# Interleaved tokenizer statistics, and a first group whose coefficients come in three pieces

### What does this kernel compute?

```python
mean = jnp.mean(x, axis=-1, keepdims=True)
var = jnp.mean(jnp.square(x - mean), axis=-1, keepdims=True)
h = (x - mean) * jax.lax.rsqrt(var + EPS) * ln_gamma + ln_beta
h = h.reshape(B, S // TOKEN_DIM, TOKEN_DIM * E)
out = jnp.einsum('bsf,fd->bsd', h, W) + b
return jax.nn.gelu(out, approximate=False)
```

### What does the change do?

One VectorE statistics instruction now reads two tokens of a tile, their values interleaved, and leaves mean and summed squares of each apart, so that a tile takes two of them in place of four, and GpSimd's coefficient routine has four instructions in place of ten. Group 0's coefficients are made in three pieces: tile 0, tile 1, and tiles 2 and 3. VectorE normalises tiles 0 and 1 of group 0 between the statistics of group 1, and tiles 2 and 3 ahead of those of group 2. The bias set-up moves from the end of VectorE's step 1 into its step 2, and group 0's bias product comes last in its accumulation, which a product with zeros opens. The core of the diff:

```diff
@@ -131,8 +132,8 @@
         tok_out = sb("tok_out", [P, NT, DX])
 
         xs = sb("xs", [P, 4 * T, TOK, D])
-        st1 = sb("st1", [P, 2, T * TOK, 6])
-        sm1 = sb("sm1", [P, 8, T * TOK])
+        st1 = sb("st1", [P, 2, T * TOK, 3])
+        sm1 = sb("sm1", [P, 2, 2, T * TOK])
         rs1 = sb("rs1", [P, 2, T * TOK])
         nm1 = sb("nm1", [P, 2, T * TOK])
         x_flat = xs[:, :, :, :].rearrange("p a j e -> p (a j e)")
@@ -238,12 +240,12 @@
             return tok_out[:, bass.ds(n, 1), 0:D].rearrange("p o d -> p (o d)")
 
 
-        SMALL1 = 9
+        SMALL1 = 3
         SMALL2 = 4
         SMALL3 = 7
         ARGMAX = 8
         ROUTE = 8
-        V_SET = 3
+        V_SET = 4
         ROWS_A = 15
         TABLE_A = 18
         TABLES = TABLE_A + 20
@@ -389,6 +391,8 @@
             pool.wait_ge(s_vb, 1)
             nc.gpsimd.memset(vb[0:64, :, :, :, DH:DH + 1], 1.0).then_inc(s_vb, 1)
             nc.gpsimd.memset(vb[64:128, :, :, :, 2 * VW - 1:2 * VW], 1.0).then_inc(s_vb, 1)
+            pool.wait_ge(s_vb, V_SET - 1)
+            nc.gpsimd.memset(zero_bf[:, :], 0.0).then_inc(s_vb, 1)
             pool.wait_ge(s_vb, V_SET)
 
             nc.gpsimd.memset(pad[:, :], 0.0).then_inc(s_padr, 1)
@@ -398,33 +402,33 @@
 
             def rstd(st, sm, n, eps, rs, nm, sem_, v0):
 
-
-                me, m2e, mo, m2o = (st[:, :, i] for i in (1, 2, 4, 5))
-                pool_ = nc.gpsimd
-                pool_.tensor_tensor(sm[:, 0, :], me, mo, ALU.subtract).then_inc(sem_, 1)
-                pool_.tensor_tensor(sm[:, 1, :], m2e, m2o, ALU.add).then_inc(sem_, 1)
-                pool_.tensor_tensor(sm[:, 4, :], me, mo, ALU.add).then_inc(sem_, 1)
+                mean, m2 = st[:, :, 1], st[:, :, 2]
+                nc.gpsimd.tensor_scalar(sm[:, 0, :], m2, 1.0 / D, eps, ALU.mult, ALU.add).then_inc(sem_, 1)
+                nc.gpsimd.tensor_scalar(sm[:, 1, :], mean, -1.0, 1.0, ALU.mult, ALU.mult).then_inc(sem_, 1)
+                after(sem_, v0 + 2)
+                nc.gpsimd.tensor_tensor(rs, sm[:, 0, :], neg_half[:, 0:n], ALU.pow).then_inc(sem_, 1)
                 after(sem_, v0 + 3)
-                pool_.tensor_tensor(sm[:, 2, :], sm[:, 0, :], sm[:, 0, :], ALU.mult).then_inc(sem_, 1)
-                pool_.tensor_scalar(sm[:, 3, :], sm[:, 1, :], 1.0 / D, eps, ALU.mult, ALU.add).then_inc(sem_, 1)
-                pool_.tensor_scalar(sm[:, 7, :], sm[:, 4, :], -0.5, 1.0, ALU.mult, ALU.mult).then_inc(sem_, 1)
-                after(sem_, v0 + 6)
-                pool_.tensor_scalar(sm[:, 5, :], sm[:, 2, :], 0.25, 0.0, ALU.mult, ALU.add).then_inc(sem_, 1)
-                after(sem_, v0 + 7)
-                pool_.tensor_tensor(sm[:, 6, :], sm[:, 5, :], sm[:, 3, :], ALU.add).then_inc(sem_, 1)
-                after(sem_, v0 + 8)
-                pool_.tensor_tensor(rs, sm[:, 6, :], neg_half[:, 0:n], ALU.pow).then_inc(sem_, 1)
-                after(sem_, v0 + 9)
-                return pool_.tensor_tensor(nm, sm[:, 7, :], rs, ALU.mult)
+                return nc.gpsimd.tensor_tensor(nm, sm[:, 1, :], rs, ALU.mult)
 
 
             def body1(u, par, runs):
                 if runs(1):
                     g, k = u - 1, (par - 1) % 2
+                    if isinstance(u, int) and u == 1:
+                        for t in range(2):
+                            c = slice(t * TOK, (t + 1) * TOK)
+                            pool.wait_ge(a_st0, t + 1)
+                            rstd(st1[:, 0, c], sm1[:, 0, :, c], TOK, EPS_TOK, rs1[:, 0, c], nm1[:, 0, c], a_sm0,
+                                 t * SMALL1).then_inc(a_c0, 1)
+                        c = slice(2 * TOK, T * TOK)
+                        pool.wait_ge(a_stats, 1)
+                        rstd(st1[:, 0, c], sm1[:, 0, :, c], 2 * TOK, EPS_TOK, rs1[:, 0, c], nm1[:, 0, c], a_small, 0
+                             ).then_inc(a_coef, 1)
+                        return
                     after(a_stats, g + 1)
                     after(a_nv, T * (g - 1))
                     after(a_na, T * (g - 1))
-                    rstd(st1[:, k], sm1, T * TOK, EPS_TOK, rs1[:, k, :], nm1[:, k, :], a_small, g * SMALL1
+                    rstd(st1[:, k], sm1[:, k], T * TOK, EPS_TOK, rs1[:, k, :], nm1[:, k, :], a_small, g * SMALL1
                          ).then_inc(a_coef, 1)
             groups(pool, body1, 1, 4, 4)
 
@@ -573,9 +577,14 @@
 
             def body1(u, par, runs):
                 g, k = u - 2, (par - 2) % 2
-                if runs(2):
+                first = isinstance(u, int) and u == 2
+                if runs(2) and not first:
                     need(act, a_coef, g + 1)
                 for t in range(T):
+                    if first and t < 2:
+                        act.wait_ge(a_c0, t + 1)
+                    if first and t == 2:
+                        act.wait_ge(a_coef, 1)
                     if runs(2):
                         slot = (par - 2) % 4 * T + t
                         for j in (2, 3):
@@ -706,23 +715,33 @@
                 mm(bank[0][:, 0:D], beta_bc[:, :], w_raw[:, j, :], start=(j == 0), stop=False)
             mm(bank[0][:, 0:D], cst[0:1, C_ONE:C_ONE + P], bias_row[:, 0, :], start=False, stop=True)
             mm(bank[1][:, 0:D], cst[0:1, C_ONE:C_ONE + P], bias_row[:, 1, :], start=True, stop=True).then_inc(s_bias_ps, 1)
-            pe.wait_ge(s_set, SET_UP)
+            pe.wait_ge(s_set, 2)
             pe.wait_ge(s_const, 7)
-
-            def bias(dst, i, last):
-                mm(dst, sel_bf[:, :], bias3[:, i:i + 1, :].to_broadcast([P, T, D]), start=True, stop=last,
-                   skip_group_check=True)
+            pe.wait_ge(s_vb, V_SET)
+
+            def bias(dst, start, stop):
+                return mm(dst, sel_bf[:, :], bias3[:, 0:1, :].to_broadcast([P, T, D]), start=start, stop=stop,
+                          skip_group_check=True)
 
 
             def product1(g, t, k):
                 n = g * T + t
+                first = isinstance(g, int) and g == 0
+                dst = bank[6 + k][:, :].rearrange("p (t d) -> p t d", t=T)
                 need(pe, a_ev, n + 1)
                 if t == 0:
                     need(pe, a_out, g - 1)
-                    bias(bank[6 + k][:, :].rearrange("p (t d) -> p t d", t=T), 0, False)
+                    if first:
+                        mm(dst, zero_bf[:, :], ident_bf[:, :].unsqueeze(1).to_broadcast([P, T, P]), start=True, stop=False,
+                           skip_group_check=True)
+                    else:
+                        bias(dst, True, False)
                 for j in range(TOK):
                     ins = mm(bank[6 + k][:, t * D:(t + 1) * D], xt[:, t % 2, j * P:(j + 1) * P], w_sc[:, j, :],
-                             start=False, stop=(j == TOK - 1 and t == T - 1), skip_group_check=True)
+                             start=False, stop=(j == TOK - 1 and t == T - 1 and not first), skip_group_check=True)
+                if first and t == T - 1:
+                    pe.wait_ge(s_set, SET_UP)
+                    ins = bias(dst, False, True)
                 ins.then_inc(a_mm, 1)
 
             def body1(u, par, runs):
@@ -1000,6 +1019,10 @@
             def body1(u, par, runs):
                 if isinstance(u, int) and u == NG:
                     token_stats(0, 0)
+                if isinstance(u, int) and u == 2:
+                    dve.wait_ge(a_coef, 1)
+                    norm_tile(0, 0, 2)
+                    norm_tile(0, 0, 3)
                 for t in range(T):
                     if runs(0):
                         slot = par * T + t
@@ -1009,24 +1032,36 @@
                             dve.wait_ge(x_in[slot], (u - par) * 4 + 16)
                         if t == 0:
                             need(dve, a_coef, u - 1)
-                        for j in range(TOK):
-                            ins = v_.bn_stats(st1[:, par % 2, t * TOK + j, :], xs[:, slot, j, :])
+                        for j in range(0, TOK, 2):
+                            c = t * TOK + j
+                            ins = v_.bn_stats(st1[:, par % 2, c:c + 2, :].rearrange("p j c -> p (j c)"),
+                                              xs[:, slot, j:j + 2, :].rearrange("p j e -> p e j"))
+                        if isinstance(u, int) and u == 0 and t < 2:
+                            ins.then_inc(a_st0, 1)
                         if t == T - 1:
                             ins.then_inc(a_stats, 1)
-                    if runs(2):
+                    if isinstance(u, int) and u == 1 and t % 2 == 0:
+                        dve.wait_ge(a_c0, t // 2 + 1)
+                        norm_tile(0, 0, t // 2)
+                    if isinstance(u, int) and u == 2:
+                        if t == 1:
+                            set_up_biases()
+                    elif runs(2):
                         g, k = u - 2, (par - 2) % 2
                         if t == 0:
                             need(dve, a_coef, g + 1)
-                        for j in (0, 1):
```

(15 more changed lines are left out.)

### Where does the old version spend its time?

One profiled execution on the slowest core, in us unless ns is written; L12 is line 12 of the kernel. 1 busy time (PEld: TensorE's weight loads), 2 busy tenths in 40 slices (PEclk: granted clock), 3 DMA queues, 4 the chain that ended last, 5 costly groups with the idle time before them and its releaser, 6 DMA issues.

```text
span 526.9 us, 14995 instructions
## 1 busy us (share of the span) xinstructions
PE 481.6 (91%) x4183; PEld 372.4 (71%) x4184; DVE 387.3 (74%) x1384; ACT 365.5 (69%) x793; POOL 363.6 (69%) x606
## 2 busy tenths in 40 slices
PE   2679999996999999999999999989789999999991
PEld 2679999983456556556565555646679999999991
DVE  6958898932678899999999999999756555555540
ACT  2679999997798778878787777764574454445540
POOL 7848888863443588888888888766777755555662
PEclk9999999998899999999999999998999999999997
DMA  9546565910000000000000000056423222222210
GB/s 314 169 127 179 177 178 167 284 39 2 1 1 2 2 12 12 23 22 22 17 22 17 17 17 22 22 150 165 119 76 103 77 73 70 69 67 64 69 57 6
DMA packets 32637, 39.95 MB, mean 76 GB/s; under 512 B 5296, under 2 KB 19250, under 8 KB 32578
## 3 DMA queue, kind: packets, MB, share of 16 engines
q1 hardware_dynamic: 27648, 30.43, 20.4%
q0 software_dynamic: 4256, 8.53, 4.8%
q10 hardware_dynamic: 674, 0.27, 0.2%
HBM read 29.88 MB, written 9.66 MB: 75 GB/s over the span
## 4 chain that ended last, share of the span: by engine, by line
PE 77%; DVE 7%; POOL 5%; issue 5%; ACT 2%; DMA 1%; SPq 0%; POOLq 0%; DVEq 0%; ACTq 0%
PE bank L843 12%; PE bank L811 12%; PE bank L799 11%; PE bank L724 7%; PE bank L904 6%; PE bank L873 6%; PE bank L737 4%; PE bank L826 3%; PE bank L917 3%; PE bank L862 3%; POOL rs L416 3%; PE bank L918 3%; PE bank L848 3%; PE bank L787 2%; PE bank L759 2%
## 5 line engine op out<-in xcount | busy, mean ns | idle before, releaser
L536 POOL DMA_INDIRECT out<-eo_b,er_b x53 | 57.1, 1078 | 41.6 <-DVE eo_b L1208 26.1
L436 POOL DMA_INDIRECT rows<-row,pos x64 | 65.2, 1020 | 17.2 <-issue 16.5
L811 PE MATMUL bank<-w_sb,xs 128*128 x552 | 73.4, 276 | 1.8 <-DVE xn_area L1208 1.1
L843 PE MATMUL bank<-xs,qt 128*64 128x512 f32 x256 | 70.6, 630 | 0.5 <-ACT xs L680 0.3
L724 PE MATMUL bank<-tok_area 128*128 128x128 f32 x512 | 69.7, 280 | 0.0
L811 PEld LDWEIGHTS bank<-w_sb,xs 128*128 128x128 f32 x552 | 67.2, 192 | 2.4 <-issue 2.3
L625 ACT ACTIVATE xs<-bank 128x512 f32<-128x512 f32 x69 | 41.2, 597 | 36.4 <-PE bank L799 35.8
L724 PEld LDWEIGHTS bank<-tok_area 128*128 128x128 f32 x512 | 64.5, 194 | 1.4
L1013 DVE BATCH_NORM_STATS2 st<-xs 128x6 f32<-128x128 f32 x256 | 54.9, 277 | 12.6 <-POOL nm L418 8.3
L1266 DVE TENSOR_REDUCE mx<-bank 128x8 f32<-128x512 f32 x64 | 44.0, 687 | 22.3 <-PE bank L848 22.1
L654 ACT ACTIVATE pe_<-pr 128x512 f32<-128x512 f32 x64 | 40.1, 626 | 28.2 <-DVE pr L1269 27.0
(11 more groups left out here) (193 smaller groups left out, 1068.1 us busy)
## 6 DMA issues: line engine op xcount, KB each, us to landing
xs<-in_x SPq DMA_DIRECT2D x64, 256.0 KB, 2.7
tok_out<-in_w SPq DMA_DIRECT2D x16, 256.0 KB, 2.8
er_b<-rows SPq DMA_DIRECT2D x53, 66.0 KB
w_sb<-in_w SPq DMA_DIRECT2D x12, 256.0 KB, 5.3
tok_area<-rows SPq DMA_DIRECT2D x16, 66.0 KB, 2.2
rows<-row,pos POOLq DMA_INDIRECT x64, 2.4
out<-eo_b,er_b POOLq DMA_INDIRECT x53
rows<-pad SPq DMA_DIRECT2D x12, 66.0 KB
```

What stands on the lines that cost most here:

```text
L436: nc.gpsimd.indirect_dma_start(out=rows[:, :], out_offset=bass.IndirectOffsetOnAxis(ap=pos[:, k, t:t + 1], axis=0), in_=row[:, k, t, 0:ROW ...
L536: nc.gpsimd.indirect_dma_start(out=out, out_offset=bass.IndirectOffsetOnAxis(ap=r[:, TOKEN:TOKEN + 1].bitcast(I32), axis=0), in_=o, in_off ...
L811: ins = mm(dst[:, 0:D], hidt[:, on.k(3), c, :], w2_sb[:, bass.ds(e2, 1), c, :], start=(c == 0), stop=(c == HC - 1))
L843: mm(sc[s * SEQ:(s + 1) * SEQ, :], qt[:, k, c:c + SEQ], kmix[:, k, :, c:c + SEQ], start=True, stop=False, skip_group_check=True)
```

### How long did it take before?

| | |
|---|---|
| time, median of 3 runs (lowest, highest) | 529.27 us (529.19, 529.39) |
| profiled execution: its own time | 528.77 us |
| profiled execution: span | 526.9 us |
| busy over the span: PE, DVE, ACT, POOL | 91%, 74%, 69%, 69% |
| chain that ended last: PE, DVE, POOL | 77%, 7%, 5% |
| from 60 to 80 us: PE, DVE, ACT, POOL busy | 19.53, 17.32, 18.90, 16.93 us |
| granted TensorE clock, mean | 0.984 of full speed |

### What was expected?

The prediction took GpSimd's coefficient routine to bound the tokenizer's steady part and VectorE's ordered list its start: 529.3 - 1.5 - 1.3 = 526.5 us, perhaps a little more from VectorE's shorter list; predicted 526.3 us, range 524.2 to 528.5.

### What happened to the run time?

New time over old: 0.9965, so close to no change.

With the change the kernel took 527.52 us (median of 14 executions, 525.56 to 528.36) against 529.11 us (527.12 to 530.07) before: a ratio of 0.9965, 95% interval 0.9954 to 0.9976. It is faster by 0.35%, which is 1.85 us; the two medians are 1.59 us apart. The profiled execution, one of the quicker ones, took 525.84 us with a span of 523.7 us.

The account below looks back on a forecast made before the run.

Parts of the forecast that it names:

- The steady part: Tokenizer after the start: GpSimd's routine shrinks from nearly 6 to 4.1 us, TensorE with ScalarE sets pace, 1.5 us off.
- VectorE's statistics: Tokenizer, per tile: two interleaved statistics are busy 0.7 us where four single ones take 0.87 us.
- The start: Tokenizer's first groups: first transposes at about 11 us, mostly not kept; group 1 transposed at 23.2 us, 1.3 us earlier.
- Both gains on the path to the end: Tokenizer to kernel end: the 1.5 and 1.3 us both shorten the end, since attention follows the last transposes.
- the clock after 124 us: After 124 us: a lower clock takes the rest of the gain, as part of the 530.5 us slower case.
- The way to a slower end: VectorE reaches group 1 at 25.5 us, ScalarE keeps the old pace, lower clock takes the rest: 530.5 us; slower 0.07.

Follow-up runs that it names:

- the long routine: Whole change, with six small operations put back into GpSimd's routine for every group after the first; 527.86 us, ratio 0.9986 to the kernel before.

### Why was the prediction right, and where its account was not?

The forecast was 526.3 us, faster by about 3 us; measured were 527.52 us and a gain of 1.85 us (ratio 0.9965, interval 0.9954 to 0.9976). Direction and range held. The main cause of the measured gain is the interleaved statistics with the short coefficient routine: put alone into the kernel before they took 525.6 and 525.8 us in two comparisons (ratios 0.9940 and 0.9944), no worse than the whole change. The groups of the tokenizer's steady part, held by GpSimd's routine before, went from 5.98 to 5.84 us. The reordered first group added nothing to the measured time.

**The steady part: right in mechanism and size.** The forecast said that GpSimd's coefficient routine set the pace there and that without it TensorE with ScalarE would hold the groups at 5.84 us, 1.5 us less in all. Measured: 1.52 us from group 2 to the end of the tokenizer, groups 5.84 us apart throughout, and a routine of 3.9 us where the forecast estimated 4.1 (5.8 before). It is the routine and not VectorE's shorter list: with six small dependent operations put back into the routine and nothing else changed, the groups went at 6.08 us and the power was back on the chain of waits, with 17.4% of it from 41 to 108 us.

**Six small operations, not the power, decided it.** The 2.9 us power was untouched. What went were operations of about 0.2 us on 16 columns, in steps that wait for one another. They used up the room that GpSimd had; now it waits about 1.9 us in each group for the norms of two groups back.

**VectorE's statistics: right in direction, over-sized.** The forecast set 0.7 us for two interleaved instructions against 0.87 us for four single ones. On the timeline a tile's statistics last 0.76 us against 0.86:

```profile
19.40 0.86 DVE L1013 BATCH_NORM_STATS2 st<-xs 128x6 f32<-128x128 f32 x4
20.18 0.58 DVE L1022 TENSOR_SCALAR xs<-xs,rs,nm 128x128 f32<-128x128 f32 x2
```

before, and after:

```profile
23.51 0.76 DVE L1037 BATCH_NORM_STATS2 st<-xs 128x6 f32<-128x256 f32 x2
24.18 0.59 DVE L1063 TENSOR_SCALAR xs<-xs,rs,nm 128x128 f32<-128x128 f32 x2
```

From the first of them to the start of the norm behind them it is 0.67 against 0.78 us. By either measure a tile saves about 0.1 us, with half as many instructions over the same elements. The Trainium skill, page "VectorE: DVE Perf Modes", section "The TRN2 errata", says that an instruction with its source in SBUF pays a fixed cost, and gives 58 cycles plus the elements at 0.96 GHz. By that, as an estimate, the four take 0.78 us and the two 0.65. This case's trace agrees, with 0.78 and 0.67 us from start to start; a single statistics instruction, though, lasts 0.277 us where that figure gives 0.194: each starts while the one before it still runs, one every 0.19 to 0.20 us.

**The start: near in size, in part by luck, and wrong in its account.** The forecast had group 1 normalised at 23.0 us, transposed at 23.2 and 1.3 us gained. VectorE's norm did start at 23.00 us, but it takes 0.59 us, so the transposes came at 23.65. The forecast also had the third piece of the coefficients at 14.8 us and it came at 15.6. The gain was 0.89 us by group 2, or 1.2 to 1.4 in the two traces of the whole change if counted from the landing of the constants, which came 0.35 us later in the first of them than before. It was also right that VectorE's ordered list holds group 1 back: with the bias set-up left out, group 1, group 2 and attention's first transposes all came 2.7 us earlier.

The step that failed was the reading that the early pieces bring that 1.3 us, as what is kept of their head start. The statistics alone transposed group 1 at 22.95 us, earlier than the whole change, and counted from the landing of the constants group 2 was 1.6 to 1.9 us ahead of the kernel before; the reordering took 0.4 us back. TensorE meets group 0 5.25 us earlier but needs VectorE again for group 1, and VectorE now waits for coefficients (1.8 us in all) where before it went on with other groups' statistics. With the reordering alone, over the old ten-instruction routine, that wait was 5.3 us and the kernel took 534.31 us, slower by 1.1%. The reordering is bearable only because the routine became short.

Nor is VectorE's shorter list the whole of the 1.6 to 1.9 us. It brought the first transposes 0.57 us earlier; the rest is that TensorE, without idle time between, left its slower pace sooner. Four transposes took 1.06 us at 21.29 us in the kernel before and 0.60 us at 20.29 us with the statistics alone. The forecast had no term for this, and its cause stays open: with one trace of the kernel before it can't be told from chance. The forecast's 1.3 us was a difference to that same trace, in which TensorE's pace and not VectorE held group 1, so that its size came out near is partly luck.

**Both gains on the path to the end: right up to attention, mis-sized at the end.** Attention's first transposes came 2.41 us earlier in the profiled execution, yet the kernel gained 1.85 us. The rest of the program is unchanged, but not its time: from there to the end the eight profiled executions of all variants took 405.6 to 408.1 us. Sorted by mean granted TensorE clock, 9 of 25 executions of the whole change had 0.981 or more, with a median span of 523.5 us, and 16 less, with 525.5 us. Of 34 executions of the kernel before, 11 had 0.981 or more (526.2 us) and 23 less (527.2 us). Within a level the change gained 2.7 and 1.7 us. The line at 0.981 was drawn afterwards and sorts the kernel before only loosely: three of its executions at 0.984 and 0.985 took 527.1 to 527.7 us. All 12 executions with the statistics alone were at 0.982 or 0.983, with a median span of 523.85 us. So the whole change is level with them at the same clock, though their medians lie 0.8 to 1.9 us below its own; that the clock is the reason fits this, but was not shown by an experiment. The forecast treated the clock after 124 us only as a risk, and no term of its sum stood for it. Why the levels are met so unevenly was not shown either.

The Trainium skill, page "TensorE: Matmul & The Clock Gate", section "The HAM clock gate", says that how busy the array was sets the level and that the point of the switch varies from run to run. The two traces of the whole change agree: TensorE was busy only 7.58 of the 12 us up to 125 us in both, and of the ten us behind that 6.0 were at 1.2 GHz in the one and 3.4 in the other.

**The way to a slower end** (VectorE comes to group 1 at 25.5 us, ScalarE keeps the old pace) did not occur: VectorE came to it at 23.00 us, and ScalarE had no idle time ahead of its norms while the groups went at 5.84 us. With the reordering over the old routine its first half is what happened, worse: group 1 was transposed at 28.21 us.

### What carries over to other kernels?

Where an engine that looks idle a sixth of the time runs a chain of small dependent operations once per round, compare the whole chain, waits included, with the round; cutting six 0.2 us operations there brought 1.5 us, and moving the first group's work around brought nothing in the measured time. Before putting a first piece ahead on an engine that works through its list in order, count what stands behind the wait that it brings: an early start of one consumer is only kept if that engine reaches the next group earlier too. And where a change is worth half a per cent, look at the mean granted clock of each execution before reading a difference between two variants from their medians.

### What was not expected of the hardware?

Stretches at the lower TensorE clock level came and went between these kernels, which differ little. Near 34 us one was there in both traces of the statistics alone (granted clock 0.83 from 30 to 40 us, four transposes 1.06 us instead of 0.60), in that of the long routine (0.83) and in that of the reordering alone (0.84 from 30 to 50 us), and not in the kernel before, without the bias set-up or in either trace of the whole change. It cost about 1.3 us: the statistics alone were 0.76 us ahead of the whole change at the transposes of group 2 and 0.58 us behind at the bias product of group 3. The landing of the constants varied from 7.97 to 8.91 us between runs, with the same loads ahead of it, and moved the start with it.
